# Half of the second MLP product moved ahead of the turn of xm and of the logits, in one step

## The diff under test

In step 16, `w2_first` on blocks 0 to 3 goes ahead of `x3_turn`, blocks 4 to 7 come behind it, and `logits` goes behind them, ahead of the second 128 tokens' products. The order in all other steps stays.

```diff
-                if b and not f:
+                if b and not f and not m:
                     x3_turn()
-                    if not m:
-                        sh_gate(1, 0, 1)
+                    sh_gate(1, 0, 1)
                     logits()
                 if m:
                     if f:
                         pe.wait_ge(s_["o_done"], 2 * k + 2)
                     if not late(k, 2):
                         pe.wait_ge(s_["w_lo"], 6)
-                    w2_first(k, range(4 if f else 8))
-                if f and b:
+                    w2_first(k, range(4))
+                if b and m:
                     x3_turn()
                 if f:
                     otr(k, 1, m)
                 if m:
-                    if f:
-                        w2_first(k, range(4, 8))
-                    else:
+                    w2_first(k, range(4, 8))
+                    if not f:
+                        logits()
                         w2_part(1, range(TAIL))
```

## The program it belongs to

```python
# x: (4, 1024, 256) float32
def attn(x):                       # 16 heads of 16, relu features, causal prefix sums
    y = layer_norm(x, ln1_scale, ln1_bias)
    x = performer_causal_attention(y @ wq, y @ wk, y @ wv) @ wo + x
    y = layer_norm(x, ln2_scale, ln2_bias)
    return x + gelu(y @ w1 + b1) @ w2 + b2       # MLP width 1024

def ffn(x):                        # 8 experts, top 1, and one shared expert, width 512
    logits = x @ gate_w
    top_id, score = argmax(logits), sigmoid(max(logits))
    routed = expert[top_id](x * score)           # silu(x @ g) * (x @ u) @ d
    return silu(x @ sh_gate) * (x @ sh_up) @ sh_down + routed

x = x + _layernorm(attn(_layernorm(x)))
x = x + _layernorm(ffn(_layernorm(x)))
```

## The kernel as it stood

| what | value |
|---|---|
| time, median of 3 runs | 958.79 us (956.48 to 959.44) |
| time of the profiled execution | 963.5 us |
| span of the profile | 961.7 us |
| TensorE busy (PE) | 899.7 us, 94% of the span |
| VectorE busy (DVE) | 584.3 us, 61% |
| ScalarE busy (ACT) | 318.9 us, 33% |
| GpSimd busy (POOL) | 358.5 us, 37% |
| chain that ended last | PE 73%, DVE 9%, issue 7%, DMA 4%, ACT 3%, POOL 2% |
| mean granted clock of TensorE | 0.982 of full speed |

### Profiler output for the unedited kernel

The page is one execution under the profiler, slowest core; times in us unless marked ns, Lnnn a source line. Parts: engine busy times, 40 slices in busy tenths (PEclk is TensorE's granted clock), DMA queues, the critical chain, the costliest instruction groups (busy, mean ns, idle before and its releaser), DMA issues.

```text
span 961.7 us, 19644 instructions
## 1 busy us (share of the span) xinstructions
PE 899.7 (94%) x6708; PEld 739.3 (77%) x6709; DVE 584.3 (61%) x1371; ACT 318.9 (33%) x636; POOL 358.5 (37%) x447
## 2 busy tenths in 40 slices
PE   6899999999999999999999689988999999999995
PEld 4688977987798789878988689988995666666663
DVE  5667778777777777777777446425424555555554
ACT  3344333424442434244334324425431111111110
POOL 2123324133423332332333300752005666666653
PEclk9999999999999999999999889999999999999999
DMA  6111412322131313132212134799213322333321
GB/s 178 39 40 34 121 46 40 72 57 64 33 76 46 74 33 76 44 69 40 64 47 45 43 100 132 149 165 310 79 45 93 89 87 88 89 89 92 88 76 40
DMA packets 67708, 76.72 MB, mean 80 GB/s; under 512 B 9873, under 2 KB 53586, under 8 KB 67666
## 3 DMA queue, kind: packets, MB, share of 16 engines
q1 hardware_dynamic: 59106, 55.37, 23.6%
q0 software_dynamic: 7984, 20.53, 7.4%
q10 hardware_dynamic: 576, 0.26, 0.2%
HBM read 45.79 MB, written 21.96 MB: 70 GB/s over the span
## 4 chain that ended last, share of the span: by engine, by line
PE 73%; DVE 9%; issue 7%; DMA 4%; ACT 3%; POOL 2%; SPq 1%; DVEq 0%; ACTq 0%; POOLq 0%
PE bank L1529 14%; PE bank L1210 11%; PE bank L1212 10%; PE bank L1211 10%; PE bank L1546 7%; PE bank L1234 6%; PE bank L1259 4%; PE bank L1277 3%; PE bank L1249 3%; DMA x3t<-scratch_xt 2%; DVE st L837 2%; PE bank L1537 2%; PE bank L1285 2%; PE bank L1414 1%; ACT ot L628 1%
## 5 line engine op out<-in xcount | busy, mean ns | idle before, releaser
L1529 PE MATMUL bank<-ew,qt 128*128 x312 | 140.6, 594 | 0.8 <-ACT qt L699 0.6
L837 DVE TENSOR_TENSOR st<-bank,cs 128x512 f32<-128x512 f32 x128 | 82.4, 685 | 39.0 <-PE bank L1234 37.8
L1529 PEld LDWEIGHTS bank<-ew,qt 128*128 128x128 f32 x312 | 56.3, 191 | 57.2 <-issue 57.2
L1210 PE MATMUL bank<-w_hi,ht_hi 128*128 128x256 f32 x256 | 79.0, 308 | 10.7 <-ACT ot L628 10.7
L1210 PE MATMUL bank<-sx_hi,sgu_hi 128*128 128x256 f32 x256 | 75.4, 294 | 10.5 <-DVE act_x L1013 8.0
L452 POOL TENSOR_TENSOR ht_lo<-ht_x,ht_hi 128x512 fp32r<-128x512 f32 x64 | 80.7, 1294 | 1.2 <-ACT ht_hi L622 1.2
L1546 PEld LDWEIGHTS bank<-ew,st 128*128 128x128 f32 x312 | 59.3, 190 | 26.3 <-issue 20.3
L1210 PE MATMUL bank<-y2t_hi,w_hi 128*128 128x256 f32 x256 | 76.6, 299 | 1.3 <-DVE y2t_lo L878 1.2
L1546 PE MATMUL bank<-ew,st 128*128 x312 | 73.8, 380 | 1.9 <-DVE st L1143 1.9
L1211 PE MATMUL bank<-sx_hi,sgu_lo 128*128 128x256 f32 x256 | 74.6, 291 | 0.0
L1212 PE MATMUL bank<-sx_lo,sgu_hi 128*128 128x256 f32 x256 | 74.5, 291 | 0.0
(11 more groups left out here) (210 smaller groups left out, 2383.1 us busy)
## 6 DMA issues: line engine op xcount, KB each, us to landing
qx<-q_hl SPq DMA_DIRECT2D x124, 64.0 KB, 2.4
xin<-in_L_attn_inputs SPq DMA_DIRECT2D x16, 256.0 KB, 2.8
xr<-in_L_attn_inputs SPq DMA_DIRECT2D x16, 256.0 KB, 3.2
scratch_hy<-hh SPq DMA_DIRECT2D x16, 256.0 KB, 2.2
scratch_xn<-xm SPq DMA_DIRECT2D x16, 256.0 KB, 2.7
scratch_xt<-x3t SPq DMA_DIRECT2D x16, 256.0 KB, 3.2
scratch_hy<-xin SPq DMA_DIRECT2D x16, 256.0 KB, 3.2
ew<-in_L_ffn_rt_gate SPq DMA_DIRECT2D x8, 512.0 KB, 10.7
```

Of the source, the lines that this page charges most:

```text
L837: nc.vector.tensor_tensor(st[j % 4][:, :, :], (S0, S1)[j % 2][:, :].rearrange("p (h n) -> p h n", h=G), causal.rearrange("p (a n) -> p a n ...
L1210: mm(dst, a[0], b[0], start=start, stop=False)
L1529: ins = mm(bank[2 * par + a][:, :], xst[par][:, c, :], w[:, c, :], start=(c == 0), stop=(c == KC - 1))
```

## A guess before measuring

The prediction took step 16's TensorE waits to be on the path that sets the end, with later stages shifting along. It summed 958.8 less 3.0 to 955.8 us, range 953.6 to 958.4.

## On the chip

About level: a run takes 0.43% less time than it did.

| | before | after |
|---|---|---|
| median of 20 runs each | 959.79 us | 955.54 us |
| ratio after to before | | 0.9957 (95% interval 0.9942 to 0.9972) |
| span of the profile | 961.7 us | 953.9 us |

The kernel became about 4.1 us faster (0.43% of 959.8 us; 2.7 to 5.6 us by the interval). One of the 20 executions after took 1461.75 us with a granted clock of 0.555; the ratio leaves it out.

The account below looks back on a forecast made before the run.

Parts of the forecast that it names:

- the path that sets the end: Step 16, MLP without a new attention block: its TensorE waits of 1.87, 0.69 and 2.50 us all bound the kernel's end.
- hold the turn of xm back: Step 16 on TensorE: the second pair of W2 blocks delays the turn of xm by 0.4 to 1.0 us.
- the logits' end: Step 16 on TensorE: logits end near 555.6 us at the pace before, or 554.4 at a faster clock.
- the end of W2: Step 16 on TensorE: W2 ends between 557.3 and 559.5 us in place of 561.3; its consumer gains 1.9 to 4 us.
- the middle, 3.0: Gain taken off the whole kernel's time: 958.8 less 3.0 is 955.8 us.
- the load of x3t for the shared expert: Ahead of the shared expert: landing moves from 558.04 to about 558.7 us, caps the gain, first product at about 560.
- The way to the other side: Delayed turn and logits push x3t store and loads into the expert-weight stream: about 960 us; slower by over 0.3%, chance 0.05.

## Looking back

### Why the prediction was right, and which term was too small

The main cause: in the one step with an MLP and no attention (step 16) TensorE no longer stands still behind the MLP's first product, W1, and so its clock no longer falls to half for the products behind. Before, it waited 1.87 us for xm, the normalised block that it has to turn, and 0.69 us for x3t, the copy of the turned block, and ran at a granted clock of 0.50 (1.2 GHz) from 550.9 to 557.8 us; after, it was granted 1.00 (2.4 GHz) over the whole stretch. Measured from y2t_x, ScalarE's first instruction of that step, the last product of the second MLP product, W2, started 3.8 us earlier (22.31 to 18.50 us, repeated as 22.36 to 18.49), the first product of the shared expert as well, and the kernel went from 959.79 to 955.54 us.

Three other kernels split this up, with one trace each. With the gap ahead of the turn filled by products that nobody reads and all real work in its old order, the last W2 product came 2.7 of these 3.8 us earlier: this is the clock's part. That kernel took 0.9968 of the time (0.9940 to 0.9996), an interval too wide to size the part at the end of the kernel. The other 1.1 us are what the real products add when they take the place of the dummies and the logits move too. With only the first four W2 blocks moved ahead of the turn it came 3.4 us earlier, with only the logits moved 2.2; the parts do not add up to 3.8, since each makes the other shorter.

The Trainium skill, page "TensorE: Matmul & The Clock Gate", section "What's actually happening", says that a hardware monitor sets the array's clock by how busy it has lately been. The traces agree: 0.50 behind the open 1.8 to 1.9 us gap in all three traces that have it, 1.00 in all four where it is filled.

Point by point:

- The prediction put the place on the path that sets the end, with the later stages shifting along. This held: of 3.8 us won at the first shared-expert product 3.9 are there at the third store of the shared expert, and the medians differ by 4.2 us (2.7 to 5.6 by the interval). Behind the third store single traces vary by more than the effect, 352.8 to 359.0 us, so there it rests on the medians.
- It said that the second pair of W2 blocks, which waits for its piece of ht_lo from GpSimd, would hold the turn of xm back by 0.4 to 1.0 us. Measured: 12.33 us behind y2t_x against 11.62, 0.7 us. The end of W2 did not suffer by it: behind the turn TensorE still waited 0.27 us for the last piece of ht_lo.
- It put the logits' end between 554.4 and 555.6 us and the end of W2 between 557.3 and 559.5, a gain of 1.9 to 4 us for what follows, and took the middle, 3.0. This term was too small: 3.8 was measured, near the fast edge of the range. It treated the clock as something that might or might not stay slow in this stretch; it follows from the gap that the change itself fills. At full clock the sum of the trace after is: first product behind the last ht_lo piece at 552.46, six products (0.82 us), logits (0.81), 24 products (2.94), 557.03. Its last product ends 18.78 us behind y2t_x, which is 557.5 on the time axis of before.
- It said that the load of x3t for the shared expert would move with the late turn from 558.0 to about 558.7, cap the gain, and let the first product go at about 560. The load did not move later: it landed 19.11 us behind y2t_x against 19.31 before, because it is issued when the store of step 16's x3t has landed, and it followed that store by 2.9 us and not 3.5. VectorE's sum and statistics behind the last W2 product set the start instead, with a wait of 2.49 us after and 2.50 before. That the first product came 21.28 us behind y2t_x, which is the forecast 560.0, is a coincidence. In the three other kernels, on one chip, the load landed 20.2 to 21.6 us behind y2t_x, and with the gap filled by dummies or only four blocks moved it did take part of the gain: it followed the store by 5.7 and 4.4 us. Why the store took longer there stays open.
- The way to the other side, a store and loads that meet the expert weights worse, was not seen: from the third to the thirteenth store two traces of the same program differ by 3.8 us, so one trace could not show a loss of that size, but the medians lie on the faster side by 2.7 us at least.
- That 955.8 us was forecast and 955.54 measured is closer than the reasoning was, and partly luck: the time before was taken as 958.8, the median of 3 runs, and is 959.79 in 20, so the base was 1.0 us low and the forecast gain about 1.2 us too small.

### What to carry to other kernels

Where TensorE waits between two runs of products, read the granted clock of the stretch behind the gap as well as the gap: here a gap of 1.87 us and one of 0.69 cost 2.6 us themselves, and the slow clock behind the first about as much again (2.7 us). Fill such a gap with products whose inputs are ready, in the order in which another engine delivers them. To learn how much of a gain is clock, fill the gap with products that nobody reads; and before putting a difference of two spans down to a change, find the stretch in which the same program differs from itself.

### What was not expected of the hardware

- When the clock comes back is uneven. Behind the gap of about 3.75 us ahead of the W1 products it was down for about 7 us in five traces and for about 10 us in two (536.2 to 546.5 us in one of after); both of these had W2 products moved ahead of the turn, but that comes later than the difference, and the second trace of after does not show it. In the second trace of after it also did not fall during the first shared-expert products, where it fell in all others, and the third store came another 1.5 us earlier (61.2 against 62.7 us behind y2t_x). No cause was tried.
- VectorE's two instructions that make xm take 2.64 us in step 16 and 0.74 us in step 17 for the same shapes; the first pair runs while GpSimd makes ht_lo, the second doesn't. All seven traces have it so (2.64 to 2.69 and 0.73 to 0.74 us). If the overlap is the cause, GpSimd's work lengthens the very wait for xm that the change fills. This was read from the traces, not tested. VectorE's timeline of the kernel before:

```profile
547.65 2.64 DVE L744 TENSOR_SCALAR xm<-hh,mv_h,rs_h 128x256 f32<-128x256 f32 x2 [1.09 <-POOL rs_h L431]
...
568.33 0.74 DVE L744 TENSOR_SCALAR xm<-hh,mv_h,rs_h 128x256 f32<-128x256 f32 x2 [1.09 <-POOL rs_h L431]
```

The Trainium skill, page "SBUF — State Buffer", section "SBUF: two separate sides", says that VectorE and GpSimd share one pair of memory ports, and that against a VectorE instruction in a mode that uses two ports whichever starts first holds the pair for its whole instruction, while the other waits. The two rows fit this and do not prove it; no run here shows in which mode the instruction ran.
